# Causal attention on eight cores: the value matmuls of a key step issued after the scores of the next step

### Which function is being tuned?

```python
x = L0_attn_x                                 # (8, 2048, 1024) f32
xn = _layernorm(x)
x = x + _L0_attn_ref(xn, Wq, Wkv, Wo, bo) + _L0_ffn_ref(xn, wg, W, b)

def _L0_attn_ref(x, Wq, Wkv, Wo, bo):
    ...
    s = jnp.einsum('bhid,bhjd->bhij', q * scale, k)
    gm = jax.lax.stop_gradient(jnp.max(s, axis=-1, keepdims=True))
    causal_mask = jnp.triu(jnp.ones((N, N), bool), 1)
    p = jnp.where(causal_mask, 0.0, jnp.exp(s - gm))
    num = jnp.einsum('bhij,bhjd->bhid', p, v)
    out = num / (jnp.sum(p, axis=-1, keepdims=True) + EPS)
    out = out.transpose(0, 2, 1, 3).reshape(B, N, H * Dh)
    return out @ Wo + bo
```

### What was edited?

In a chunk, the two value matmuls (into psE and psF) of step j are issued after the scores and exponentials of step j + 1; those of the last step follow the loop. pt_ar is used as 6 slots of 512 columns where it was 4.

```diff
             for c in range(4):
-                for j in range(4 * c + 4):
+                nj = 4 * c + 4
+
+                def emit_n(j, c=c, nj=nj):
+                    voff = max(0, 128 * j - 512 * c)
+                    for h01 in range(2):
+                        nps = psE if h01 == 0 else psF
+                        pt = pt_ar[:, 512 * ((2 * j + h01) % 6):
+                                   512 * ((2 * j + h01) % 6) + 512]
+                        mm(nps[0:65, voff:512],
+                           vT[:, j, 65 * h01:65 * h01 + 65],
+                           pt[:, voff:512],
+                           start=(j == 0), stop=(j == nj - 1),
+                           tag=f"n{pr}_{h01}_{c}_{j}")
+
+                for j in range(nj):
                     voff = max(0, 128 * j - 512 * c)
                     diag = j >= 4 * c
-                    pts = []
                     for h01 in range(2):
...
-                        pt = pt_ar[:, 512 * ((2 * j + h01) % 4):
-                                   512 * ((2 * j + h01) % 4) + 512]
+                        pt = pt_ar[:, 512 * ((2 * j + h01) % 6):
+                                   512 * ((2 * j + h01) % 6) + 512]
                         act(pt[:, voff:512], sps[:, voff:512], AF.Exp,
                             scale=0.125, tag=f"e{pr}_{h01}_{c}_{j}")
-                        pts.append(pt)
-                    for h01 in range(2):
-                        nps = psE if h01 == 0 else psF
-                        mm(nps[0:65, voff:512],
-                           vT[:, j, 65 * h01:65 * h01 + 65],
-                           pts[h01][:, voff:512],
-                           start=(j == 0), stop=(j == 4 * c + 3),
-                           tag=f"n{pr}_{h01}_{c}_{j}")
+                    if j > 0:
+                        emit_n(j - 1)
+                emit_n(nj - 1)
```

### Where does the old version spend its time?

How to read it: one execution, slowest core, us unless ns; L and a number is a source line. 1 busy time by engine, 2 the same in 40 slices (tenths; PEclk the granted TensorE clock), 3 DMA queues, 4 the chain that set the end, 5 groups by cost and what they waited for, 6 DMA issues and landing times.

```text
span 2526.5 us, 17855 instructions; the slowest of 8 cores (2500.3 to 2526.5 us)
## 1 busy us (share of the span) xinstructions
PE 1351.0 (53%) x5758; PEld 504.3 (20%) x5809; DVE 429.7 (17%) x750; ACT 445.2 (18%) x818; POOL 82.0 (3%) x114
## 2 busy tenths in 40 slices
PE   0000000012666666666667566676667676667777
PEld 0000000000212112121121111212124343323333
DVE  3100000023211111121120211202122212123332
ACT  3100000000042341413324133241421010100000
POOL 0001111101000000000000000000000000000000
PEclk9999999999856557575565755657569899889898
DMA  3499999941200001010010300001304565421111
GB/s 105 107 152 171 163 160 172 166 75 16 31 0 9 13 0 21 0 11 11 0 21 0 41 13 0 9 0 23 53 0 76 92 109 92 84 75 67 50 50 42
DMA packets 296418, 144.25 MB, mean 57 GB/s; under 512 B 264295, under 2 KB 264584, under 8 KB 296328
## 3 DMA queue, kind: packets, MB, share of 16 engines
q1 hardware_dynamic: 244184, 84.33, 16.2%
q0 software_dynamic: 52144, 58.77, 15.7%
HBM read 134.68 MB, written 8.39 MB: 57 GB/s over the span
## 4 chain that ended last, share of the span: by engine, by line
PE 41%; DMA 30%; DVE 11%; ACT 8%; issue 7%; SPq 1%; DVEq 0%; ACTq 0%; POOLq 0%
PE psB L427 13%; DMA ar<-x_rot 8%; PE psC L427 7%; PE psF L427 6%; DMA wt_ar<-ar 6%; DMA ar<-ar 6%; PE psE L427 6%; ACT pt_ar L438 6%; PE psA L427 6%; PE psD L427 4%; DVE pairs L442 3%; DMA ar<-Wf 3%; DMA gm_ar<-pairs 2%; DMA xnfm_ar<-xn_tm 2%; DVE gm_ar L844 2%
## 5 line engine op out<-in xcount | busy, mean ns | idle before, releaser
L438 ACT ACTIVATE pt_ar<-psC 128x512 bf16<-128x512 f32 (+1 forms) x320 | 170.5, 533 | 838.7 <-PE psC L427 615.7
L427 PE MATMUL psA<-wgp,ar 128*128 128x8 bf16 x1024 | 37.1, 168 | 482.3 <-DMA ar<-ar 482.3
L427 PE MATMUL psE<-pt_ar,pairs 128*65 128x512 bf16 (+1 forms) x320 | 173.9, 544 | 226.2 <-ACT pt_ar L438 140.4
L427 PE MATMUL psB<-xnfm_ar,pairs 128*128 128x512 bf16 x752 | 204.0, 417 | 87.6 <-DVE pairs L442 83.8
L427 PE MATMUL psF<-pt_ar,pairs 128*65 128x512 bf16 (+1 forms) x320 | 173.3, 542 | 34.8 <-ACT pt_ar L438 17.7
L438 ACT ACTIVATE pt_ar<-psD 128x512 bf16<-128x512 f32 (+1 forms) x320 | 169.5, 530 | 20.4 <-PE psD L427 20.0
L427 PE MATMUL psD<-pairs 64*128 64x512 bf16 (+1 forms) x320 | 171.4, 536 | 0.0
L427 PE MATMUL psC<-pairs 64*128 64x512 bf16 (+1 forms) x320 | 171.1, 535 | 0.0
L442 DVE CAST attn<-psE 64x512 bf16<-64x512 f32 x32 | 21.8, 683 | 710.6 <-PE psE L427 710.6
L427 PEld LDWEIGHTS psA<-wgp,ar 128*128 128x128 bf16 x1024 | 33.2, 104 | 486.2 <-issue 486.0
L427 PEld LDWEIGHTS psB<-xnfm_ar,pairs 128*128 128x128 bf16 x768 | 73.3, 104 | 222.3 <-issue 165.4
(11 more groups left out here) (138 smaller groups left out, 1195.2 us busy)
## 6 DMA issues: line engine op xcount, KB each, us to landing
ar<-x_rot POOLq DMA_DIRECT2D x64, 512.0 KB, 7.1
ar<-x_own SPq DMA_DIRECT2D x32, 512.0 KB, 3.7
ar<-Wf POOLq DMA_DIRECT2D x8, 2048.0 KB, 15.6
out<-ar SPq DMA_DIRECT2D x16, 512.0 KB, 2.9
pairs<-Wkv POOLq DMA_DIRECT2D x16, 256.0 KB, 6.0
pairs<-Wq POOLq DMA_DIRECT2D x8, 256.0 KB, 4.4
wt_ar<-Wo POOLq DMA_DIRECT2D x1, 2048.0 KB, 15.1
ar<-ar SPq DMA_TRANSPOSE x64, 4.5
```

Of the source, the lines that this page charges most:

```text
L427: t.matmul(a, b, c, start=s1, stop=s2),
L438: s.activation(o, i, f, bias=b, scale=sc),
```

### How long did it take before?

| | |
|---|---|
| median of 3 runs | 2523.7 us (2521.16 to 2525.27) |
| the profiled execution: its time | 2528.14 us |
| span of its slowest core (core 4) | 2526.5 us |
| PE busy | 1351.0 us (53%) |
| ACT busy | 445.2 us (18%) |
| DVE busy | 429.7 us (17%) |
| granted TensorE clock, mean of core 4 | 0.781 |
| granted clock 1156 to 1246 us (steps of attention) | 0.50 |
| granted clock 1256 to 1266 us (projections of q, k, v) | 1.00 |

### What was expected?

TensorE at its lower clock, waiting for exponentials, was taken to set attention's pace. Savings of 146 us below the diagonal and 40 us in diagonal steps gave 2523.7 - 186 = 2338 us; with a little clock, 2330 us, range 2180 to 2375.

### Faster or slower?

Faster: a run takes 8.8% less time than it did.

| | before | after |
|---|---|---|
| median of 10 runs | 2521.62 us (2514.51 to 2527.24) | 2299.33 us (2288.64 to 2308.55) |
| ratio | | 0.9119, 95% interval 0.9098 to 0.9141 |
| span of the slowest core in the profile | 2526.5 us | 2291.4 us (core 6) |
| PE / ACT busy | 1351.0 / 445.2 us | 1313.7 / 445.2 us |
| granted clock, mean of that core | 0.781 | 0.816 |

The kernel is 222 us faster; the prediction was 2330 us with a range of 2180 to 2375.

What follows compares the result with a forecast made beforehand.

Steps and rivals of the forecast that it cites:

- The step below the diagonal: Attention, 512-column steps: 2.48 us falls to an average of 1.72, with psD coming to 1.94 us in every other step.
- 146 were forecast: Attention, below the diagonal: 0.76 us saved in each of 8 x 24 steps, 146 us.
- One term of that sum: TensorE's own work in a step below the diagonal: about 0.46 + 1.03 = 1.49 us.
- The diagonal steps and the starts of chunks: Attention, 128 diagonal steps: smaller waits lost, by estimate 0.3 us each with the starts of chunks, 40 us.
- The clock: Attention stage: the denser stream may raise TensorE's clock in part; little counted on, 2338 us taken to 2330.
- The time of about 2150 us: Whole kernel, if the raised TensorE clock held throughout the attention stage: about 2150 us.
- The rival: Attention: wait moves to psC and psD, scores no longer side by side, 192 x 0.46 us added, 2612 us; slower 0.02.

### Why was the prediction right?

**The main cause is that TensorE no longer waits for the exponentials it has just made possible.** Before the change TensorE stood idle for 0.84 us in a 512-column step below the diagonal, until the first head's exponential was there for the value matmuls: 140.4 us in 168 of its 192 such steps. Left in the old order but reading a tile that was ready, so that only this wait was gone, the kernel took 2311.8 us, against 2299.3 us with the change and about 2522 us before. So the order as such is not needed for the gain; it gives by covering the wait. The other part of the edit, six slots in place of four, is worth nothing measurable: with four slots and the new order the ratio was 0.9119, the same.

**The step below the diagonal, forecast at 1.72 us on average with a late psD in every other step: right.** Steps of 1.53 and 1.91 us alternate in the trace of the changed kernel, 1.72 on average: psC and psD, the one score buffer of each head, must be read by the older exponential before new scores go there, and psD is late in every other step. By chunks, 4 more steps below the diagonal added 9.98 us before (41.86 - 31.88) and 6.99 us after (31.42 - 24.43): 2.49 and 1.75 us a step, 0.74 us saved, 143 us where 146 were forecast. One term of that sum was a little short: TensorE's own work was put at 0.46 us for both heads' scores, which none of the lines shown gives; scores to values take 0.53 us (1218.89 to 1219.42 in the changed kernel), and a step without waits 1.53 us in place of 1.49. That the wait moved to the scores' single buffers was confirmed by giving them a second pair: with every wait gone from these steps they took 1.53 us each at the lower clock.

**The diagonal steps and the starts of chunks, put by estimate at 0.3 us a step and 40 us: right in kind, too small.** They gave 205 - 143 = 62 us, 0.48 us a step. Counted by run, the new order in the diagonal steps alone (with the last step before them in each chunk) saved 9.7 us a pair, 78 us; below the diagonal alone it saved 16.3 us a pair at the lower clock, 130 us. The estimate leaned on the recorded waits, and these show less than a wait costs. A 256-column diagonal step before (core 4):

```profile
1164.47 0.39 PE L427 MATMUL psC<-pairs 64*128 64x256 bf16 x1
...
1165.18 0.38 ACT L438 ACTIVATE pt_ar<-psC 128x256 bf16<-128x256 f32 x1 [1.28 <-PE psC L427]
1165.34 0.29 PE L427 MATMUL psD<-s_c_negid,s_c_L 128*128 128x128 bf16 x1
...
1165.71 0.40 PE L427 MATMUL psE<-pt_ar,pairs 128*65 128x256 bf16 x1
1165.72 0.38 ACT L438 ACTIVATE pt_ar<-psD 128x256 bf16<-128x256 f32 x1 [0.16 <-PE psD L427]
...
1166.25 0.39 PE L427 MATMUL psF<-pt_ar,pairs 128*65 128x256 bf16 x1 [0.15 <-ACT pt_ar L438]
...
1166.58 0.28 PE L427 MATMUL psC<-pairs 64*128 64x128 bf16 x1
```

the same step, still in the old order, with value matmuls that read a tile that is ready (core 4):

```profile
1195.44 0.39 PE L427 MATMUL psC<-pairs 64*128 64x256 bf16 x1
...
1196.40 0.42 PE L427 MATMUL psE<-wb,pairs 128*65 128x256 bf16 x1
...
1196.61 0.42 PE L427 MATMUL psF<-wb,pairs 128*65 128x256 bf16 x1
...
1196.96 0.29 PE L427 MATMUL psC<-pairs 64*128 64x128 bf16 x1
```

and in the changed kernel (core 6), where psE and psF are the 384-column ones of the step before:

```profile
914.45 0.39 PE L427 MATMUL psC<-pairs 64*128 64x256 bf16 x1
...
915.32 0.29 PE L427 MATMUL psD<-s_c_negid,s_c_L 128*128 128x128 bf16 x1
...
915.40 0.53 PE L427 MATMUL psE<-pt_ar,pairs 128*65 128x384 bf16 x1
...
915.72 0.53 PE L427 MATMUL psF<-pt_ar,pairs 128*65 128x384 bf16 x1
...
916.18 0.29 PE L427 MATMUL psC<-pairs 64*128 64x128 bf16 x1
```

Before, psE and psF each start 0.15 us after the end of the exponential that they read (1165.18 + 0.38 = 1165.56 and 1165.72 + 0.38 = 1166.10). Without these two waits the step takes 1.52 us in place of 2.11, so they cost 0.59 us, of which the record shows 0.15 us as idle: most of each wait lies under the matmul ahead, which is still in flight. psE to psF alone is 0.54 us before, 0.21 us without the waits, and 0.32 us in the changed kernel with half as many columns again.

**The clock, on which the forecast counted for 8 us: it gave about 19.** Chunks 1 to 3 of all pairs would have taken 8 x 70.7 us at the lower clock alone and took 547.1 us on average over the cores. Before, at most one of the 224 full-width psE matmuls of a core ran at 2.4 GHz. After, 19 to 33 did, in stretches such as 846 to 863 us on core 6; ahead of that one the engine had been busy without a recorded gap since 840.3 us. With only the diagonal steps in the new order, the waits of 0.84 us stay in the others and again at most one ran at 2.4 GHz. But a stream without a gap does not ensure it: core 6 was recorded busy for all of 8.00 us from 1218 us, and the whole of that chunk of 31.4 us stayed at 0.50. The late psD hides in these 8.00 us; with a second pair of score buffers it is gone, and there too core 6 stayed at 0.50 through 10.40 us without a gap:

```profile
693.30:703.70 10.40, 10.40 (x33) 2.95 (x33) 0.00 (x0) 5.43 (x12) 0.00 (x0) 0.50 0.00 0
```

The Trainium skill ("TensorE: Matmul & The Clock Gate", What's actually happening) states that the gate opens after the engine has been busy for a sustained stretch; these traces disagree, by the 8.00 and the 10.40 us at 0.50. What tells the chunks apart in which the clock rises is left open.

**The forecast of 2330 us lay 31 us above the measured 2299.3.** About 22 us of that are the diagonal steps and chunk starts and 11 us the clock; the step below the diagonal goes the other way by 3 us. The time of about 2150 us that the forecast named for an upper clock throughout was given without a sum, and no run shows it.

**The rival, that the wait only moves to psC and psD and the time grows to 2612 us: it did not come.** The wait moved in part (23.2 us before psC, nearly all in the second step of each chunk, and 0.4 us before psD in every other step), but the two older value matmuls run while the exponentials read psC and psD, and at 1.91 us even the longer step is shorter than the 2.48 us of before. A strong form of it did show in one of the kernels tried: with the scores of odd steps in the halves of one PSUM tensor that the kernel's own tracking takes as one piece, the second head waited for the first and the kernel took 2445 us.

### What carries over to other kernels?

When an engine waits in each step for a result it has just caused, give it one step of older work in between; the gain is what the wait costs from start to start (here a step of 2.48 us against 1.53 without any wait, 0.95 us, where 0.84 us were recorded as idle), less what the next single buffer then makes it wait (0.38 us in every other step, 0.19 on average). That can be computed ahead from one step's timeline (forecast 0.76 us, measured 0.74). The first steps of a loop have no older work to put in between, so each chunk here still waits once. Then look at that buffer: a second pair of score tiles brought a further 6% (ratio 0.8583 against 0.9119), but only when the dependency tracking knew the two halves of a PSUM tensor as separate. Size overlap by the distance from start to start, not by recorded idle time, which leaves out the part of a wait that lies under a matmul in flight.

### What did the runs show of the hardware?

- The granted clock does not follow from recorded busy time alone: 8.00 of 8.00 us busy at 0.50 in the changed kernel and 10.40 of 10.40 with a second pair of score buffers, while the projections of before (core 4, 1256 to 1262 us) run at 1.00 with 0.94 us idle between groups of 1.89 us.
- A gain in density can pay twice. With the second pair of score buffers the steps at the lower clock went from 1.72 to 1.53 us, and the full-width psE matmuls at 2.4 GHz from 19 to 33 of a core's 224 to about 130. Of the further 129 us (2299.3 to 2170.2; 135 us by the two ratios) the shorter steps (192 x 0.19 = 36 us) and the wait that was left before psC (23 us) explain 59 at most at the lower clock; the rest, at least 70 us, is put down to the clock.
- Scores of two heads on partitions 0 to 63 and 64 to 127 start within 0.02 us of each other, and the value matmul behind them 0.53 us after the first. Where the second head's scores had to wait 0.40 us for their buffer, it started 0.91 us after the first (1220.42 to 1221.33 in the changed kernel), so most of the overlap is lost.
